# Expert stages: the hidden rows transposed by a DMA instead of TensorE, with deeper buffers and a longer lead

## The chip, the core and the metric

The kernel runs on one core of one Trainium2 chip. The metric is device time in microseconds of that core for one whole execution, lower is better. A core has TensorE (PE, its weight loads listed apart as PEld), VectorE (DVE), ScalarE (ACT), GpSimd (POOL) and SyncE (SP); SP here only issues DMAs and waits.

## What is computed

Two layers of gated cross-attention followed by a routed mixture of experts, on 2,048 tokens of 256 features. The change touches only the expert stages, which are, per layer:

```python
def _expert_stack(x, W1, b1, W2, b2):
    h = jax.nn.gelu(jnp.einsum('btd,edf->ebtf', x, W1) + b1[:, None, None, :], approximate=False)
    return jnp.einsum('ebtf,efd->ebtd', h, W2) + b2[:, None, None, :]
# layer 0: 15 routed experts, top 3 of a softmax; a shared expert is computed elsewhere
weights = jax.nn.softmax(x @ gW + gb, axis=-1)
topv, topi = jax.lax.top_k(weights, TOP_K)
router_enc = jnp.einsum('ebtd,bte->btd', router_out, gated)
# layer 1: 8 experts, top 2
x = x + jnp.tanh(g_ffn[0]) * _L0_ffn_ref(_layernorm(x), ...)
x = x + jnp.tanh(g_ffn[1]) * _L1_ffn_ref(_layernorm(x), ...)
```

Features are 256 wide, the hidden rows 512 wide.

## The kernel before

The program is a chain of stages, each a block in which every engine runs its own instruction list in order: attention and gating, `route`, `experts`, `combine`, once for layer 0 and once for layer 1. `route` sorts the (token, expert) pairs into tiles of 128 rows that all belong to one expert. `experts` runs over these tiles: 62 in layer 0 and 39 in layer 1. All expert weights lie in SBUF already, as pairs of f16 numbers (a high and a low part), so each product is three f16 matmuls: high by high, high by low, low by high.

For one tile t the work is, in order:

- POOL gathers 128 token rows of 256 f32 into `xin` (`gather`, four buffers).
- PE turns them by two transposing matmuls (`turn_x`); ACT casts the high part `xh`, DVE subtracts to get the low part `xl`.
- PE multiplies by W1 (`hidden`, six matmuls of 512 columns) into the single PSUM buffer `ps_h`.
- DVE scales and adds the bias row (`bias_hidden`) into the single buffer `h_pre`; ACT applies Gelu (`active`) into `h`.
- PE turns the 128x512 hidden rows by four transposing f32 matmuls (`turn_h`, line 1118) into `ps_t`; ACT casts the high part `hh` (`hidden_high`), DVE subtracts for the low part `hl` (`hidden_low`).
- PE multiplies by W2 (`rows_out`, twelve matmuls of 256 columns); DVE adds the output bias (`keep`) into `y`, and POOL scatters the 128 rows to DRAM.

PE's list per turn of its loop is hidden(t+2), turn_h(t+1), rows_out(t), turn_x(t+4). DVE's is bias_hidden(t+2), hidden_low(t+1), keep(t), columns_low(t+4).

In layer 0 the first bias row of each tile's expert is not kept in SBUF. SP loads it by a broadcasting DMA of 256 KB into one of three buffers `b1` (line 1071). SP's list holds nothing else in this stage: it reads the tile's expert number, waits until `bias_hidden` of three tiles earlier has freed the buffer, and issues. In layer 1 (`streamed` is false) all bias rows lie in SBUF and SP has no work in the stage.

Of the kernel before, what the change touches and what calls it, by code (L numbers as in the profile page):

```python
# [22 lines left out]
F32 = mybir.dt.float32  # L23
# [84 lines left out]
class Build:  # L108
# [918 lines left out]
    def experts(self, L):  # L1027
# [4 lines left out]
        streamed = shared > 0  # L1032
        pre = f"l{L}_e_"
        sem = lambda name: self.sem(pre + name)
        with ExitStack() as tmp:
# [5 lines left out]
            hh, hl = sb("hh", [P, 2, HC, P], F16), sb("hl", [P, 2, HC, P], F16)  # L1041
            y = sb("y", [P, 2, D], F32)
# [8 lines left out]
            h_turned, hh_ready, hl_ready = sem("h_turned"), sem("hh_ready"), sem("hl_ready")  # L1051
            y_done, y_ready = sem("y_done"), sem("y_ready")
            x_in = self.x_in
            y_stored = [sem(f"y_stored{u}") for u in range(2)]
# [9 lines left out]
            if streamed:  # L1064
                @block.sync
                def _(sp):
                    for t in range(N):
                        e = sp.value_load(self.eid[0:1, t:t + 1], min_val=shared, max_val=n_exp - 1)
                        if t >= BB:
                            sp.wait_ge(h_biased, t - BB + 1)  # L1070
                        sp.dma_start(b1[:, t % BB, :], ins["biases0"][bass.ds(e, 1), 0:HID].broadcast_to([P, HID])).then_inc(b1_in[t % BB], 16)

            @block.gpsimd
            def _(pool):
                for n in range(N + 1):
                    if n + XB < N:
                        a = n + XB
                        pool.wait_ge(x_turned, a - XB + 1)
                        self.gather(a)
                    if n >= 1:  # L1080
                        c = n - 1
                        pool.wait_ge(y_ready, c + 1)
                        nc.gpsimd.indirect_dma_start(self.yg, bass.IndirectOffsetOnAxis(ap=self.dest_of_slot[:, c:c + 1], axis=0),  # L1083
                                                     y[:, c % 2, :], None).then_inc(y_stored[c % 2], 16)
                for u in range(2):
                    pool.wait_ge(y_stored[u], 16 * ((N + 1 - u) // 2))

            @block.tensor
            def _(pe):
# [13 lines left out]
                def hidden(t):  # L1103
                    pe.wait_ge(xl_ready, t + 1)
                    if t >= 1:
                        pe.wait_ge(h_biased, t)
                    for c in range(DC):
                        for part, w in ((xh, 0), (xh, 1), (xl, 0)):
                            mm = nc.tensor.matmul(ps_h[:], part[:, t % 2, c, :], weight(t, w, c * HID, HID),  # L1109
                                                  start=(c == 0 and part is xh and w == 0), stop=(c == DC - 1 and part is xl))  # L1110
                    mm.then_inc(h_done, 1)

                def turn_h(t):
                    pe.wait_ge(h_ready, t + 1)
                    if t >= 1:
                        pe.wait_ge(hl_ready, t)
                    for c in range(HC):
                        mm = nc.tensor.transpose(ps_t[:, c * P:(c + 1) * P], h[:, t % 2, c * P:(c + 1) * P], self.ident[:])  # L1118
                    mm.then_inc(h_turned, 1)

                def rows_out(t):
                    pe.wait_ge(hl_ready, t + 1)
                    if t >= 2:
                        pe.wait_ge(y_ready, t - 1)
                    for c in range(HC):
                        for part, w in ((hh, 0), (hh, 1), (hl, 0)):
                            mm = nc.tensor.matmul(ps_y[:, t % 2, 0:D], part[:, t % 2, c, :], weight(t, w, DC * HID + c * D, D),  # L1127
                                                  start=(c == 0 and part is hh and w == 0), stop=(c == HC - 1 and part is hl))
                    mm.then_inc(y_done, 1)
# [4 lines left out]
                for t in range(-2, N):  # L1134
                    if t + 2 < N:
                        hidden(t + 2)
                    if t + 3 < N:
                        e_of[t + 3] = pe.value_load(self.eid[0:1, t + 3:t + 4], min_val=shared, max_val=n_exp - 1)
                    if 0 <= t + 1 < N:
                        turn_h(t + 1)  # L1140
                    if t >= 0:
                        rows_out(t)
                    if t + 4 < N:
                        turn_x(t + 4)

            @block.scalar
            def _(act):
# [6 lines left out]
                def active(t):  # L1154
                    if t >= 2:
                        act.wait_ge(h_turned, t - 1)
# [11 lines left out]
                for t in range(-2, N):  # L1168
                    if 0 <= t + 1 < N:
                        hidden_high(t + 1)  # L1170
                    if t + 2 < N:
                        active(t + 2)
                    if t + 4 < N:
                        columns_high(t + 4)

            @block.vector
            def _(dve):
# [9 lines left out]
                def bias_hidden(t):  # L1187
# [6 lines left out]
                    nc.vector.scalar_tensor_tensor(out=h_pre[:], in0=ps_h[:], scalar=1.0 / WSCALE,  # L1194
# [3 lines left out]
                def hidden_low(t):  # L1198
                    dve.wait_ge(hh_ready, t + 1)
                    if t >= 2:  # L1200
                        dve.wait_ge(y_done, t - 1)
                    nc.vector.tensor_tensor(hl[:, t % 2].rearrange("p c t -> p (c t)"), ps_t[:], hh[:, t % 2].rearrange("p c t -> p (c t)"),  # L1202
                                            ALU.subtract).then_inc(hl_ready, 1)

                def keep(t):
                    dve.wait_ge(y_done, t + 1)
                    if t >= 2:
                        dve.wait_ge(y_stored[t % 2], 16 * (t // 2))
                    if streamed and t == 0:
                        dve.wait_ge(self.tables_in, 16)  # L1210
                    nc.vector.scalar_tensor_tensor(out=y[:, t % 2, :], in0=ps_y[:, t % 2, 0:D], scalar=1.0 / WSCALE, in1=out_bias_row(e_of[t]),  # L1211
# [6 lines left out]
                for t in range(-2, N):  # L1218
                    if t + 2 < N:
                        bias_hidden(t + 2)  # L1220
                    if 0 <= t + 1 < N:
                        hidden_low(t + 1)
                    if t >= 0:
                        keep(t)
                    if t + 4 < N:
                        columns_low(t + 4)
# [355 lines left out]
```

## Time and profile before

| what | us |
|---|---|
| median of three timed runs | 841.17 (839.01 to 849.39) |
| the profiled execution: its own time | 846.01 |
| the profiled execution: span of the trace | 844.3 |
| the expert stage of layer 0, from 269 | 211 |
| the expert stage of layer 1, from 687 | 134 |

Times inside the profile are microseconds from the start of the span. "Granted clock" (PEclk) is the share of its full clock that TensorE was allowed. An engine's list is in order, so an instruction that waits holds back all behind it.

### The profile page before, as it was taken

What the parts mean: (1) busy time and instruction counts of PE and PEld (TensorE: products, weight loads), DVE (VectorE), ACT (ScalarE), POOL (GpSimd) and SP (SyncE); (2) the same over time, 40 slices, a digit from 0 to 9 for tenths busy, and PEclk for the clock granted to TensorE, in tenths of its full rate; (3) what the DMA queues carried; (4) which work ended last, traced back from release to release, by engine and by line L of the source; (5) the groups of instructions that cost most, each with busy time, mean ns of one, the idle gap of its engine ahead of it and who ended that gap; (6) DMA issues with size and microseconds to landing.
All of it is one profiled execution on the core that took longest, in us unless ns stands there. A gap on an engine that the chain in (4) does not pass through costs nothing. (4 is left out here: it accounts for less than half of the span.)

```text
span 844.3 us, 17398 instructions
## 1 busy us (share of the span) xinstructions
PE 752.6 (89%) x5413; PEld 576.9 (68%) x5414; DVE 568.7 (67%) x1191; ACT 404.6 (48%) x833; POOL 388.5 (46%) x419
## 2 busy tenths in 40 slices
PE   3699999799997999999999889599999169999988
PEld 2578888556664777777777568388887137777766
DVE  2678888799862666666666444379998756666653
ACT  2166666466663444444444424176666124444434
POOL 2435564545545465655656300435453335565630
PEclk9999999989999999999999987799999579999999
DMA  5102222141335555555555282113323412222219
GB/s 168 53 27 94 94 89 90 61 151 50 127 125 154 150 159 161 165 159 161 159 161 161 85 251 75 50 32 107 112 95 95 161 39 70 82 82 81 84 57 299
DMA packets 53344, 96.59 MB, mean 114 GB/s; under 512 B 9382, under 2 KB 32298, under 8 KB 53132
## 3 DMA queue, kind: packets, MB, share of 16 engines
q1 hardware_dynamic: 43564, 69.00, 26.4%
q0 software_dynamic: 9696, 26.49, 9.3%
q8 instruction: 50, 0.82, 0.4%
q14 instruction: 34, 0.28, 0.1%
HBM read 75.88 MB, written 19.58 MB: 113 GB/s over the span
## 5 line engine op out<-in xcount | busy, mean ns | idle before, releaser
L1083 POOL DMA_INDIRECT expert_rows_out<-l_e_y,dest_of_slot x101 | 99.7, 987 | 124.4 <-DVE l_e_y L1211 124.4
L1127 PE MATMUL l_e_ps_y<-weights,l_e_hh 128*128 x808 | 137.9, 273 | 0.4 <-DVE l_e_hl L1202 0.4
L1164 ACT CAST l_e_hh<-l_e_ps_t 128x512 f16<-128x512 f32 x101 | 59.1, 585 | 137.6 <-PE l_e_ps_t L1118 137.6
L1109 PE MATMUL l_e_ps_h<-weights,l_e_xh 128*128 x404 | 121.8, 384 | 2.9 <-DVE l_e_h_pre L1194 2.1
L787 POOL DMA_INDIRECT l_xin<-rows_normalised,row_of_slot x101 | 99.0, 981 | 42.4 <-issue 36.7
L1127 PE MATMUL l_e_ps_y<-weights,l_e_hl 128*128 x404 | 110.1, 273 | 0.0
L1202 DVE TENSOR_TENSOR l_e_hl<-l_e_ps_t,l_e_hh 128x512 f16<-128x512 f32 x101 | 69.8, 691 | 32.5 <-ACT l_e_hh L1164 32.5
L1127 PEld LDWEIGHTS l_e_ps_y<-weights,l_e_hh 128*128 128x128 f16 x808 | 79.0, 98 | 9.1 <-issue 0.9
L622 PE MATMUL l_ps_ta<-l_vals,weights 128*128 128x102 f32 (+1 forms) x640 | 78.0, 277 | 0.0
L1109 PE MATMUL l_e_ps_h<-weights,l_e_xl 128*128 x202 | 77.5, 384 | 0.0
L622 PEld LDWEIGHTS l_ps_ta<-l_vals,weights 128*128 128x128 f32 (+1 forms) x640 | 74.1, 192 | 0.2
L525 POOL TENSOR_TENSOR rstd<-rstd,neg_half 128x1 f32<-128x1 f32 x32 | 21.3, 666 | 113.6 <-DVE rstd L687 106.1
L1158 ACT ACTIVATE l_e_h<-l_e_h_pre 128x512 f32<-128x512 f32 x101 | 63.9, 633 | 6.2 <-DVE l_e_h_pre L1194 6.2
L1152 ACT CAST l_e_xh<-l_e_ps_x 128x256 f16<-128x256 f32 x101 | 37.4, 372 | 60.4 <-PE l_e_ps_x L1100 60.4
L1194 DVE SCALAR_TENSOR_TENSOR l_e_h_pre<-l_e_ps_h,l_e_b 128x512 f32<-128x512 f32 x62 | 42.9, 691 | 31.5 <-PE l_e_ps_h L1109 31.5
L1479 POOL TENSOR_TENSOR d_hl<-d_h,d_hh 128x512 f16<-128x512 f32 x32 | 44.0, 1375 | 43.7 <-ACT d_hh L1456 43.6
L1118 PEld LDWEIGHTS l_e_ps_t<-ident,l_e_h 128*128 128x128 f32 x404 | 50.4, 141 | 19.8 <-ACT l_e_h L1158 0.9
L714 DVE TENSOR_REDUCE l_smax<-l_ps_s 128x16 f32<-128x1232 f32 x32 | 45.8, 1430 | 24.7 <-PE l_ps_s L549 24.7
L1118 PE MATMUL l_e_ps_t<-ident,l_e_h 128*128 128x128 f32 x404 | 60.6, 273 | 0.4 <-DVE l_e_hl L1202 0.4
L1109 PEld LDWEIGHTS l_e_ps_h<-weights,l_e_xh 128*128 128x128 f16 x404 | 39.6, 98 | 30.4 <-issue 5.3
L1184 DVE TENSOR_TENSOR l_e_xl<-l_e_ps_x,l_e_xh 128x256 f16<-128x256 f32 x101 | 42.7, 424 | 19.4 <-ACT l_e_xh L1152 12.7
L1411 PE MATMUL d_ps_h<-xt_all,weights 128*128 128x512 f16 x192 | 48.6, 392 | 1.1 <-PEq L442 1.1
(212 smaller groups left out, 1566.1 us busy)
## 6 DMA issues: line engine op xcount, KB each, us to landing
weights<-in_weights SPq DMA_DIRECT2D x32, 512.0 KB, 3.7
l_e_b<-in_biases SPq DMA_DIRECT2D x62, 256.0 KB, 3.4
d_stage<-in_weights SPq DMA_DIRECT2D x18, 512.0 KB, 4.0
weights<-expert_rows_out SPq DMA_DIRECT2D x16, 384.0 KB, 5.8
rows_normalised<-l_rows_n SPq DMA_DIRECT2D x32, 128.0 KB, 1.7
weights<-expert_rows_out SPq DMA_DIRECT2D x16, 256.0 KB, 6.3
weights<-in_biases SPq DMA_DIRECT2D x1, 3072.0 KB, 10.0
x_all<-in_x SPq DMA_DIRECT2D x4, 512.0 KB, 7.4
```

The lines of the kernel that those rows point to most:

```text
L622: mm = nc.tensor.matmul(ps_av[:, w0:w0 + VW, :].rearrange("p h e -> p (h e)"), probs_t[0:chunk_rows(c), c, :], vals[0:chunk_rows(c), n // ...
L714: nc.vector.tensor_reduce(smax[:, a % 2], scores, AX_X, ALU.max).then_inc(smax_done, 1)
L787: self.nc.gpsimd.indirect_dma_start(self.xin[:, a % XB, :], None, self.xd, bass.IndirectOffsetOnAxis(ap=self.row_of_slot[:, a:a + 1], axis ...
L1083: nc.gpsimd.indirect_dma_start(self.yg, bass.IndirectOffsetOnAxis(ap=self.dest_of_slot[:, c:c + 1], axis=0), y[:, c % 2, :], None).then_in ...
L1109: mm = nc.tensor.matmul(ps_h[:], part[:, t % 2, c, :], weight(t, w, c * HID, HID), start=(c == 0 and part is xh and w == 0), stop=(c == DC ...
L1118: mm = nc.tensor.transpose(ps_t[:, c * P:(c + 1) * P], h[:, t % 2, c * P:(c + 1) * P], self.ident[:])
L1127: mm = nc.tensor.matmul(ps_y[:, t % 2, 0:D], part[:, t % 2, c, :], weight(t, w, DC * HID + c * D, D), start=(c == 0 and part is hh and w = ...
L1158: nc.scalar.activation(h[:, t % 2, :], h_pre[:], ACT.Gelu).then_inc(h_ready, 1)
L1164: nc.scalar.copy(hh[:, t % 2].rearrange("p c t -> p (c t)"), ps_t[:]).then_inc(hh_ready, 1)
L1202: nc.vector.tensor_tensor(hl[:, t % 2].rearrange("p c t -> p (c t)"), ps_t[:], hh[:, t % 2].rearrange("p c t -> p (c t)"), ALU.subtract).t ...
L1411: mm = nc.tensor.matmul(self.ps_h[:, i % 2, :], weight(i, w, c * HID + hc * P, P), b.xt[:, part, c, g * GROUP * P:(g + 1) * GROUP * P], st ...
L1479: self.nc.gpsimd.tensor_tensor(self.hl[:, i % self.HB, :], self.h[:, i % 2, :], self.hh[:, i % self.HB, :], ALU.subtract).then_inc(self.hl ...
```

## The change

Three things change in `experts`, for both layers.

1. `turn_h` goes from PE. ACT casts the high part from `h` in SBUF, DVE subtracts there, and both parts lie side by side in `h_parts` (128 rows of 1,024 f16). SP then issues one transposing DMA per tile into `h_t`, and `rows_out` reads its stationary operand from there. On DVE `hidden_low(a-1)` still stands behind `bias_hidden(a)`.
2. PE runs `hidden` four tiles ahead of `rows_out` instead of two. `ps_h` has two buffers, `h_t` four, `h_parts` three, `y` three. POOL issues the gather of tile c+9 ahead of the scatter of tile c (before: tile c+5 ahead of it).
3. SP's list in layer 0 is now turn_h(t), then the bias row of tile t+3, in turn. Three bias rows are issued ahead of the loop.

The core of the diff:

```diff
+        LEAD, HT, HB, YB = 4, 4, 3, 3
-            hh, hl = sb("hh", [P, 2, HC, P], F16), sb("hl", [P, 2, HC, P], F16)
-            y = sb("y", [P, 2, D], F32)
+            h_parts, h_t = sb("h_parts", [P, HB, 2, HID], F16), sb("h_t", [P, HT, 2, HC, P], F16)
+            y = sb("y", [P, YB, D], F32)
-            ps_x, ps_h, ps_t, ps_y = psb("ps_x", [P, 2, 512]), psb("ps_h", [P, HID]), psb("ps_t", [P, HID]), psb("ps_y", [P, 2, 512])
+            ps_x, ps_h, ps_y = psb("ps_x", [P, 2, 512]), psb("ps_h", [P, 2, HID]), psb("ps_y", [P, 2, 512])
-            if streamed:
-                @block.sync
-                def _(sp):
-                    for t in range(N):
-                        e = sp.value_load(self.eid[0:1, t:t + 1], min_val=shared, max_val=n_exp - 1)
-                        if t >= BB:
-                            sp.wait_ge(h_biased, t - BB + 1)
-                        sp.dma_start(b1[:, t % BB, :], ins["biases0"][bass.ds(e, 1), 0:HID].broadcast_to([P, HID])).then_inc(b1_in[t % BB], 16)
+            @block.sync
+            def _(sp):
+                def turn_h(t):
+                    sp.wait_ge(hl_ready, t + 1)
+                    if t >= HT:
+                        sp.wait_ge(y_done, t - HT + 1)
+                    sp.dma_start_transpose(h_t[:, t % HT].rearrange("p w c t -> p (w c) t"),
+                                           h_parts[:, t % HB].rearrange("p w n -> p (w n)")).then_inc(h_turned[t % HT], 16)
+
+                def bias_in(t):
+                    e = sp.value_load(self.eid[0:1, t:t + 1], min_val=shared, max_val=n_exp - 1)
+                    if t >= BB:
+                        sp.wait_ge(h_biased, t - BB + 1)
+                    sp.dma_start(b1[:, t % BB, :], ins["biases0"][bass.ds(e, 1), 0:HID].broadcast_to([P, HID])).then_inc(b1_in[t % BB], 16)
+
+                if streamed:
+                    for t in range(BB):
+                        bias_in(t)
+                for t in range(N):
+                    turn_h(t)
+                    if streamed and t + BB < N:
+                        bias_in(t + BB)
-                for n in range(N + 1):
-                    if n + XB < N:
-                        a = n + XB
+                for a in range(XB, N + XB + LEAD + 1):
+                    if a < N:
                         pool.wait_ge(x_turned, a - XB + 1)
                         self.gather(a)
-                    if n >= 1:
-                        c = n - 1
+                    if a >= XB + LEAD + 1:
+                        c = a - XB - LEAD - 1
                         pool.wait_ge(y_ready, c + 1)
-                def turn_h(t):
-                    pe.wait_ge(h_ready, t + 1)
-                    if t >= 1:
-                        pe.wait_ge(hl_ready, t)
-                    for c in range(HC):
-                        mm = nc.tensor.transpose(ps_t[:, c * P:(c + 1) * P], h[:, t % 2, c * P:(c + 1) * P], self.ident[:])
-                    mm.then_inc(h_turned, 1)
-
                 def rows_out(t):
-                    pe.wait_ge(hl_ready, t + 1)
+                    pe.wait_ge(h_turned[t % HT], 16 * (t // HT) + 16)
                 def hidden_high(t):
-                    act.wait_ge(h_turned, t + 1)
-                    if t >= 2:
-                        act.wait_ge(y_done, t - 1)
-                    nc.scalar.copy(hh[:, t % 2].rearrange("p c t -> p (c t)"), ps_t[:]).then_inc(hh_ready, 1)
+                    act.wait_ge(h_ready, t + 1)
+                    if t >= HB:
+                        act.wait_ge(h_turned[(t - HB) % HT], 16 * ((t - HB) // HT) + 16)
+                    nc.scalar.copy(h_parts[:, t % HB, 0, :], h[:, t % 2, :]).then_inc(hh_ready, 1)
-                for t in range(-2, N):
-                    if 0 <= t + 1 < N:
-                        hidden_high(t + 1)
-                    if t + 2 < N:
-                        active(t + 2)
-                    if t + 4 < N:
-                        columns_high(t + 4)
+                for a in range(N):
+                    active(a)
+                    if a + 2 < N:
+                        columns_high(a + 2)
+                    hidden_high(a)
-                for t in range(-2, N):
-                    if t + 2 < N:
-                        bias_hidden(t + 2)
-                    if 0 <= t + 1 < N:
-                        hidden_low(t + 1)
+                for t in range(-LEAD, N):
+                    a = t + LEAD
+                    if a < N:
+                        bias_hidden(a)
+                    if 1 <= a <= N:
+                        hidden_low(a - 1)
                     if t >= 0:
                         keep(t)
-                    if t + 4 < N:
-                        columns_low(t + 4)
+                    if a + 2 < N:
+                        columns_low(a + 2)
```

PE's list before, in the middle of layer 0's tiles: the end of one `hidden`, `turn_h`, and the start of `rows_out`.

```order
L1109 MATMUL l_e_ps_h<-weights,l_e_xl 128x512
L1138 TENSOR_LOAD expert_of_tile
L1118 MATMUL l_e_ps_t<-ident,l_e_h 128x128 x4
L1127 MATMUL l_e_ps_y<-weights,l_e_hh 128x256
```

The same place in PE's list after the change.

```order
L1124 MATMUL l_e_ps_h<-weights,l_e_xl 128x512
L1146 TENSOR_LOAD expert_of_tile
L1134 MATMUL l_e_ps_y<-weights,l_e_h_t 128x256
```

The four transposing matmuls between `hidden` and `rows_out` are gone, and nothing stands in their place.

SP's list before, in the middle of layer 0's tiles (ISA rows are register and wait instructions; a wait stands in brackets), two bias rows long.

```order
L1068 TENSOR_LOAD expert_of_tile
L1068 ISA x2
L1071 ISA [waits l0_e_h_biased]
L1071 DMA l_e_b<-in_biases 128x512
L1068 TENSOR_LOAD expert_of_tile
```

SP's list at the same place after the change, from one transposing DMA to the next.

```order
L1072 DMA_TRANSPOSE l_e_h_t<-l_e_h_parts 128x8x128 [waits l0_e_y_done,l0_e_hl_ready]
L1076 TENSOR_LOAD expert_of_tile
L1076 ISA x2
L1079 ISA [waits l0_e_h_biased]
L1079 DMA l_e_b<-in_biases 128x512
L1072 DMA_TRANSPOSE l_e_h_t<-l_e_h_parts 128x8x128 [waits l0_e_y_done,l0_e_hl_ready]
```

Each bias row now stands behind a transposing DMA that itself waits for DVE's `hidden_low`.

DVE's list after the change at that place: the low part of the tile before stands behind the bias of the next.

```order
L1198 SCALAR_TENSOR_TENSOR l_e_h_pre<-l_e_ps_h,l_e_b 128x512 [waits l0_e_b1_in2,l0_e_h_ready,l0_e_h_done]
L1204 TENSOR_TENSOR l_e_h_parts<-l_e_h,l_e_h_parts 128x512 [waits l0_e_hh_ready]
L1213 ISA [waits l0_e_y_stored1,l0_e_y_done]
L1213 SCALAR_TENSOR_TENSOR l_e_y<-l_e_ps_y,xt_all 128x256
L1188 TENSOR_TENSOR l_e_xl<-l_e_ps_x,l_e_xh 128x256 [waits l0_e_h_done,l0_e_xh_ready]
```

The order of DVE's four passes is that of before; their operands have moved from PSUM to SBUF in the second of them.

## Rows read from the trace of the kernel before

**Rows 1.** The stages: busy time of each engine per stretch, granted clock, DMA.

```profile
core 0: us, PE busy (x) PEld busy (x) DVE busy (x) ACT busy (x) POOL busy (x), PEclk, DMA share, GB/s
269.00:480.00 211.00, 206.42 (x1488) 151.78 (x1488) 138.25 (x248) 92.09 (x186) 117.03 (x120) 0.99 0.51 153
687.00:821.00 134.00, 129.67 (x936) 95.72 (x936) 86.91 (x156) 57.86 (x117) 74.21 (x76) 0.99 0.24 76
```

**Rows 2.** The same view, of the steady middles of layer 0 and layer 1.

```profile
281.00:470.00 189.00, 188.00 (x1373) 139.59 (x1372) 127.22 (x229) 84.87 (x171) 111.08 (x114) 1.00 0.52 158
...
697.00:812.00 115.00, 115.00 (x850) 86.51 (x849) 78.66 (x142) 52.91 (x107) 66.64 (x68) 1.00 0.24 79
```

**Rows 3.** Timeline of PE over one tile: start, duration, engine, line, instructions merged.

```profile
331.02 0.60 PE L1118 MATMUL l_e_ps_t<-ident,l_e_h 128*128 128x128 f32 x4
...
331.46 0.38 PE L1127 MATMUL l_e_ps_y<-weights,l_e_hh 128*128 x2
...
332.77 0.38 PE L1100 MATMUL l_e_ps_x<-ident,l_xin 128*128 128x128 f32 x2
...
332.99 0.59 PE L1109 MATMUL l_e_ps_h<-weights,l_e_xh 128*128 x2
...
334.28 0.60 PE L1118 MATMUL l_e_ps_t<-ident,l_e_h 128*128 128x128 f32 x4
```

**Rows 4.** The page, groups of instructions: the transposing matmuls that go, all tiles.

```profile
L1118 PE MATMUL l_e_ps_t<-ident,l_e_h 128*128 128x128 f32 x404 | 60.6, 273 | 0.4 <-DVE l_e_hl L1202 0.4
```

**Rows 5.** The bias loads of line 1071: durations min/median/max, time to landing.

```profile
L1071 SPq DMA_DIRECT2D l_e_b<-in_biases x62: 337/338/357, 269.0 to 464.3; - x62
...
DMA to landing us min/median/max: 3.2/3.4/5.0
```

**Rows 6.** Timeline of SP: the first and third bias load, and one in steady state.

```profile
269.04 0.36 SPq L1071 DMA_DIRECT2D l_e_b<-in_biases  x1
...
271.27 0.34 SPq L1071 DMA_DIRECT2D l_e_b<-in_biases  x1
...
332.09 0.34 SPq L1071 DMA_DIRECT2D l_e_b<-in_biases  x1
```

**Rows 7.** Timeline of DVE and ACT over the same tile.

```profile
331.22 0.69 DVE L1194 SCALAR_TENSOR_TENSOR l_e_h_pre<-l_e_ps_h,l_e_b 128x512 f32<-128x512 f32 x1 [0.47 <-PE l_e_ps_h L1109]
...
331.66 0.58 ACT L1164 CAST l_e_hh<-l_e_ps_t 128x512 f16<-128x512 f32 x1 [1.36 <-PE l_e_ps_t L1118]
...
332.14 0.63 ACT L1158 ACTIVATE l_e_h<-l_e_h_pre 128x512 f32<-128x512 f32 x1
332.27 0.69 DVE L1202 TENSOR_TENSOR l_e_hl<-l_e_ps_t,l_e_hh 128x512 f16<-128x512 f32 x1 [0.36 <-ACT l_e_hh L1164]
...
333.09 0.42 DVE L1211 SCALAR_TENSOR_TENSOR l_e_y<-l_e_ps_y,xt_all 128x256 f32<-128x256 f32 x1
...
333.59 0.42 DVE L1184 TENSOR_TENSOR l_e_xl<-l_e_ps_x,l_e_xh 128x256 f16<-128x256 f32 x1
```

**Rows 8.** Timeline, attention stage: a DVE pass from SBUF to SBUF, 1,024 wide.

```profile
561.95 1.22 DVE L725 SCALAR_TENSOR_TENSOR weights<-weights 128x1024 f16<-128x1024 f32 x1
```

**Rows 9.** Timeline of POOL: one scatter and one gather of the same tile turn.

```profile
330.30 0.99 POOL L1083 DMA_INDIRECT expert_rows_out<-l_e_y,dest_of_slot  x1 [1.00 <-DVE l_e_y L1211]
...
331.59 0.97 POOL L787 DMA_INDIRECT l_xin<-rows_normalised,row_of_slot  x1 [0.30 <-issue]
```

**Rows 10.** The page, DMA issues: size and median time to landing.

```profile
l_e_b<-in_biases SPq DMA_DIRECT2D x62, 256.0 KB, 3.4
...
rows_normalised<-l_rows_n SPq DMA_DIRECT2D x32, 128.0 KB, 1.7
```

**Rows 11.** Timeline of PE at the end of layer 0's tiles.

```profile
475.35 0.38 PE L1127 MATMUL l_e_ps_y<-weights,l_e_hh 128*128 x2
...
476.56 0.27 PE L1127 MATMUL l_e_ps_y<-weights,l_e_hl 128*128 x1
...
477.00 0.46 PE L1127 MATMUL l_e_ps_y<-weights,l_e_hh 128*128 x2 [0.18 <-DVE l_e_hl L1202]
```

More of the change, by code:

```diff
@@ L1082, in _ @@
                         pool.wait_ge(y_ready, c + 1)
                         nc.gpsimd.indirect_dma_start(self.yg, bass.IndirectOffsetOnAxis(ap=self.dest_of_slot[:, c:c + 1], axis=0),
-                                                     y[:, c % 2, :], None).then_inc(y_stored[c % 2], 16)
-                for u in range(2):
-                    pool.wait_ge(y_stored[u], 16 * ((N + 1 - u) // 2))
+                                                     y[:, c % YB, :], None).then_inc(y_stored[c % YB], 16)
@@ L1088, in _ @@
+                for u in range(YB):
+                    pool.wait_ge(y_stored[u], 16 * ((N + YB - 1 - u) // YB))
             @block.tensor
@@ L1125, in rows_out @@
                     for c in range(HC):
-                        for part, w in ((hh, 0), (hh, 1), (hl, 0)):
-                            mm = nc.tensor.matmul(ps_y[:, t % 2, 0:D], part[:, t % 2, c, :], weight(t, w, DC * HID + c * D, D),
-                                                  start=(c == 0 and part is hh and w == 0), stop=(c == HC - 1 and part is hl))
+                        for part, w in ((0, 0), (0, 1), (1, 0)):
+                            mm = nc.tensor.matmul(ps_y[:, t % 2, 0:D], h_t[:, t % HT, part, c, :], weight(t, w, DC * HID + c * D, D),
+                                                  start=(c == 0 and part == 0 and w == 0), stop=(c == HC - 1 and part == 1))
                     mm.then_inc(y_done, 1)
@@ L1133, in _ @@
                 turn_x(1)
-                for t in range(-2, N):
-                    if t + 2 < N:
-                        hidden(t + 2)
-                    if t + 3 < N:
-                        e_of[t + 3] = pe.value_load(self.eid[0:1, t + 3:t + 4], min_val=shared, max_val=n_exp - 1)
-                    if 0 <= t + 1 < N:
-                        turn_h(t + 1)
+                for t in range(-LEAD, N):
+                    a = t + LEAD
+                    if a < N:
+                        hidden(a)
+                    if a + 1 < N:
+                        e_of[a + 1] = pe.value_load(self.eid[0:1, a + 1:a + 2], min_val=shared, max_val=n_exp - 1)
                     if t >= 0:
                         rows_out(t)
-                    if t + 4 < N:
-                        turn_x(t + 4)
+                    if a + 2 < N:
+                        turn_x(a + 2)
             @block.scalar
@@ L1193, in bias_hidden @@
                         dve.wait_ge(b1_in[t % BB], 16 * (t // BB) + 16)
-                    nc.vector.scalar_tensor_tensor(out=h_pre[:], in0=ps_h[:], scalar=1.0 / WSCALE,
+                    nc.vector.scalar_tensor_tensor(out=h_pre[:], in0=ps_h[:, t % 2, :], scalar=1.0 / WSCALE,
                                                    in1=b1[:, t % BB, :] if streamed else bias_row(e_of[t], 0, HID),
@@ L1217, in _ @@
                 columns_low(1)
-                for t in range(-2, N):
-                    if t + 2 < N:
-                        bias_hidden(t + 2)
-                    if 0 <= t + 1 < N:
-                        hidden_low(t + 1)
+                for t in range(-LEAD, N):
+                    a = t + LEAD
+                    if a < N:
+                        bias_hidden(a)
+                    if 1 <= a <= N:
+                        hidden_low(a - 1)
                     if t >= 0:
                         keep(t)
-                    if t + 4 < N:
-                        columns_low(t + 4)
+                    if a + 2 < N:
+                        columns_low(a + 2)
         self.gather_ctx.close()
```

23 lines of the change are left out of this document (11 added, 12 removed).

## Prediction

> **What bounds the kernel now.** I read the busy time by stretch first, since the change touches two stages only. The expert stages fill 211 us and 134 us of the 844.3 us span [rows 1]. In their steady middles PE is busy 188.00 of 189.00 us and 115.00 of 115.00 us at a granted clock of 1.00 (the level of 2.4 GHz), while DVE has a third of its time free and DMA runs at a share of 0.52 in layer 0 and 0.24 in layer 1 [rows 2]. So PE's own work sets the pace, and nothing is waited for.
>
> The timeline of PE gives the price of a tile. I measure from the start of one group to the start of the next, since matmul durations overlap. From one `turn_h` to the next, 334.28 - 331.02 = 3.26 us; of this `turn_h` takes 331.46 - 331.02 = 0.44, `rows_out` 332.77 - 331.46 = 1.31, `turn_x` 0.22 and `hidden` 334.28 - 332.99 = 1.29 us [rows 3]. There are 404 / 4 = 101 tiles [rows 4], of which 62 are layer 0's (one bias load each) [rows 5] and 39 layer 1's.
>
> **The part that goes.** Without `turn_h` PE needs 3.26 - 0.44 = 2.82 us a tile. Over 101 tiles that is 44.4 us, the most that the change can give. (The busy column shows 60.6 us for these matmuls [rows 4]; it counts overlaps, so I don't use it.) The question is whether everything else can run at 2.82 us.
>
> **The other engines.** POOL needs two steps a tile, each 1.29 us from issue to issue (331.59 - 330.30), so 2.58 us: under 2.82 us [rows 9]. DVE: 0.69 (bias), 0.42 and 0.42 stay [rows 7]. The low part now has both operands in SBUF; its price lies between half of a 1,024-wide SBUF pass, 0.61 us [rows 8], and today's 0.69, and I take 0.65. That is 2.18 us in all. ACT: 0.58, 0.63 and a cast of the rows under 0.4, about 1.6 us. None of them binds.
>
> **The wait that is added.** Before, SP's list in layer 0 held bias loads alone, and a load was issued 332.09 - 331.91 = 0.18 us after the bias pass three tiles earlier had ended [rows 6, 7]. Landing takes 3.4 us [rows 5] and three tiles are 9.8 us, so it was never late. Now the load for tile t+3 stands in SP's list behind the transposing DMA of tile t, which waits for the low part of tile t, and that pass stands on DVE behind the bias pass of tile t+1. So the load for t+3 leaves only after the bias pass of t+1, and must land before the bias pass of t+3: two tiles, not three. The chain from the start of one bias pass to the start of the one two tiles later is
>
> - bias pass of t+1: 0.69 [rows 7]
> - low part of t: 0.65, as above
> - DVE to SP: 0.18 [rows 6, 7]
> - SP busy with the transposing DMA: T, unknown
> - expert number and registers: two bias loads follow 2.23 us apart over two steps (269.04 to 271.27), so 1.11 each, less the 0.34 of the issue itself: 0.77 [rows 6, 5]
> - issue to landing: 3.4 [rows 5]
> - what the load loses in the same queue behind the transposing DMA: q, unknown
>
> which sums to 5.69 + T + q. With x = T + q a tile of layer 0 takes 5.69/2 + x/2 = 2.845 + x/2 us. What is queued behind the waiting bias pass on DVE is the low part, `keep` and the low columns, thus SP, POOL and PE: the whole pipeline takes the pace of this chain. At x = 0.83 it is no faster than today.
>
> **How large x is.** The trace has no transposing DMA. From below, T is the 0.34 us of a plain issue of SP [rows 5], and q nothing. From above: POOL spends 0.99 us on an indirect transfer of 128 rows [rows 9], 7.7 ns a piece; the transposing DMA cuts 256 KB into 1,024 pieces of 256 B (128 rows of 8), so 7.9 us. Between ends this far apart I take the geometric mean, 1.6 us. For q, the data time: layer 1's tile moves 256 KB by 1 KB rows in a DMA share of 0.24 of 3.26 us [rows 2], 0.78 us for 256 pieces on 16 engines, 49 ns a piece. A piece of 256 B costs between a quarter of it and the same, so 1,024 pieces take 0.78 to 3.1 us, and 1.6 in the middle. Most of that passes while SP is busy and during the 0.77 us behind it; I leave q = 0.3 and get x = 1.9.
>
> **Layer 0.** 2.845 + 0.95 = 3.80 us a tile, 0.54 more than today; for 62 tiles +33 us.
>
> **Layer 1.** There is no bias load in SP's list, so only T itself and the transfer's landing count. `rows_out` follows `hidden` by four tiles, 11.3 us at 2.82. The chain between them is the bias pass 0.69, one whole tile until the next bias pass has ended (2.8; Gelu's 0.63 and the high part's 0.6 pass beneath it), the low part 0.65, 0.18, T 1.6, landing 3.4: 9.3 us, which fits. `h_parts` comes round in three tiles, 8.5 us, and is held for 0.6 (high part), 1.6 (the rest of that tile), 0.65, 0.18, 1.6 and 3.4, 8.0 us: that fits barely. I take the full gain: 39 x 0.44 = -17 us. If the landing is 5.0 us, the slowest of today's loads [rows 5], the buffer is held for 9.6 us and a third of the excess of 1.1 comes back on each tile, +14 us: the cover is thin.
>
> **Ends of the stages.** At the end of layer 0 PE waits 0.3 us between the last two `rows_out` (476.56 to 477.00, less the 0.11 of a matmul) [rows 11]. After the change the last `rows_out` needs the whole chain from the last `hidden`: 0.4 + 0.69 + 0.63 + 0.6 + 0.65 + 0.18 + 1.6 + 3.4 = 8.2 us, of which three `rows_out` cover 3.9. That is 4 us more per stage, and the first tiles differ little: +8 us for both.
>
> **The other edits.** Gathers leave earlier, and a third `y` buffer and a second `ps_h` buffer take waits away that hardly exist (PE was never idle): nothing gained by themselves. They are hidden under PE; without this cover the gathers' 3.4 us or so of landing would show, as 0.6 us a tile at most.
>
> **The sum** is +33 - 17 + 8 = +24 us against the profiled execution's 846.0, so 870. The median of the timed runs shown is 841.2; the same sum on it gives 865. In general the sum is 31x - 35, so it is zero at x = 1.1.
>
> **A rule weighed.** The rows only bound the data time of a transposing DMA, 0.78 to 3.1 us a tile. The Trainium skill, "DMA: Bandwidth & Descriptors", section "Latency and other measured facts", gives an effective 261 GB/s for it, which would be an estimated 1.0 us for 256 KB, in the lower part of those bounds. By that page q would be nothing, and the sum 9 us smaller, 856. No row here shows it.
>
> **The rivals.**
>
> Cheap issue, faster. If SP spends on a transposing DMA what it spends on a plain one, x = 0.34: layer 0 runs at 3.02 us a tile, -15; layer 1 -17; ends +8; -24 us, so 817. It speaks for this that SP's 0.34 us is the same for every one of 62 loads [rows 5]; against it, that no such load is cut into 1,024 pieces. It decides for "faster" below x = 0.58, where the sum reaches -17 us.
>
> The change that does nothing. With x from 0.6 to 1.3 what PE gives up in layer 1 and what layer 0 loses cancel: -16 to +5 us, about 835.
>
> The DMA engines become the bound. Layer 0's tile already needs 0.52 x 3.26 = 1.7 us of all engines [rows 2]. With 2.6 us for the transposed pieces that is 4.3 us a tile, +64 us; layer 1 has 0.78 + 2.6 = 3.4 us, +5; with the ends 919. With the upper bound of 3.1 it is 975. Against it: it needs that a 256 B piece costs nearly a 1 KB one.
>
> Blocks one after the other. If each 128x128 block of the eight is turned only when the one before has landed, at the 1.7 us of the shortest landing of a tile-sized transfer [rows 10], a tile takes 13.6 us and the kernel gains 101 x 10.3 = 1,040 us, so 1,880. Nothing in the trace speaks for such a serial transfer; the plain ones overlap. The Trainium skill, "VectorE: DVE Perf Modes", section "The three transpose paths", gives 1,309 ns for one 128x128 block by DMA; eight in series would be an estimated 10.5 us a tile, 1,570 us in all. The trace can't show it.
>
> **How the numbers follow.** The chain through SP with x from 1.3 to 2.8: 0.45, and its own range is 846 to 893 us. Cheap issue 0.22. Cancelling 0.15. DMA engines 0.14. Serial blocks 0.04. Two per cent, 17 us, is about what a measurement of this kernel tells from no change. Of the 0.45 about 0.13 lies below x = 1.7 and so within 2%. That gives slower 0.32 + 0.14 + 0.04 = 0.50, within 2% 0.13 + 0.15 = 0.28 less a little at its lower edge, faster 0.22 and that little. The range of 815 to 930 leaves out the cost of the DMA bound's upper half and the serial blocks (about 0.1) and a small part below.
>
> **What would show it.** In the profile after: SP's transposing DMA near 1.6 us (decides T); DVE's bias pass of layer 0 waiting for the bias load, never so before; tiles of layer 0 near 3.8 us and of layer 1 near 2.8 us apart; PE idle in layer 0 behind `h_t` or the low columns; some 4 us of idle PE at each stage's end. It would be wrong if SP's issue is short, if ACT's high part waits for `h_t` (landing over 5 us), or if the DMA share goes to 0.9 and over.

## The result and the profile after

The changed kernel takes 866.67 us in the median (862.56 to 868.47, four runs), the kernel before 842.67 us in the runs beside it. The ratio is 1.027 with a 95% interval of 1.023 to 1.031: slower. The profiled execution took 862.56 us, its span is 860.9 us, 16.6 more than the 844.3 of before.

| | before, us | after, us |
|---|---|---|
| layer 0's expert stage, first `hidden` to last `keep` | 270.4 to 479.1: 208.7 | 269.8 to 515.5: 245.7 |
| layer 1's expert stage, the same | 688.9 to 819.8: 130.9 | 721.8 to 836.2: 114.4 |

Layer 0 lost 37.0 us, layer 1 gained 16.5 us. Together that is 20.5 us. The spans differ by 3.9 less; that part lies outside the stages that were changed, and one execution against another doesn't settle it.

Here is the view of busy time by stretch for the kernel after, of the middle of layer 0's tiles and then of layer 1's, with the columns of [rows 1].

```profile
300.00:490.00 190.00, 152.45 (x967) 92.34 (x965) 99.37 (x194) 67.88 (x145) 95.89 (x97) 0.99 0.95 202
...
735.00:815.00 80.00, 80.00 (x571) 56.27 (x569) 60.77 (x116) 43.00 (x86) 62.40 (x57) 1.00 0.98 185
```

In [rows 2] PE was busy 188.00 of 189.00 us in layer 0. Now it is busy 152.45 of 190.00 us: it has stopped being the bound. In layer 1 it is still busy all the time. The DMA share is near 1 in both, also in layer 1, where PE waits for nothing.

The waits of the kernel after in the same stretch of layer 0 (who waited for whom, total us, times, longest):

```profile
ACT l_e_h L1164 <- DVE l_e_h_pre L1198: 123.0, 49, 4.9
POOL expert_rows_out L1098 <- DVE l_e_y L1213: 78.2, 45, 4.0
DVE l_e_h_pre L1198 <- DMA l_e_b<-in_biases: 76.8, 42, 4.1
PEld l_e_ps_h L1124 <- issue: 46.2, 45, 3.2
PE l_e_ps_h L1124 <- DVE l_e_xl L1188: 35.6, 39, 3.0
```

The third row is the one the others lead back to: DVE's bias pass waits for its bias load 42 times, which it never did before. ACT's Gelu waits for this pass. Behind it on DVE stand `keep`, for which POOL waits, and the low columns, for which PE waits. The fourth row, idle time of PE's weight loads, has no releaser in the view. SP's own wait in 150 us of layer 0 is for the low part of the hidden rows, which also stands behind the bias pass:

```profile
SPq L1072 <- DVE l_e_h_parts L1204: 44.4, 35, 3.5
```

The lines of SP's transposing DMA, its register work and its bias load after (durations in ns, min/median/max), answering to [rows 5], and the two landings, first of the transposing DMA, then of the bias load:

```profile
L1072 SPq DMA_TRANSPOSE l_e_h_t<-l_e_h_parts x101: 1232/1247/1980, 276.3 to 831.0; - x101
...
DMA to landing us min/median/max: 2.7/3.8/6.9
```

```profile
L1076 SPq TENSOR_LOAD <-expert_of_tile x62: 266/518/827, 267.3 to 503.2; - x62
L1076 SPq FUSED_REGOPS  x62: 152/159/181, 267.8 to 503.6; - x62
```

```profile
DMA to landing us min/median/max: 3.3/3.8/6.2
```

And the timeline of DVE and SP over the chain in layer 0, as in [rows 6, 7]:

```profile
349.42 0.69 DVE L1198 SCALAR_TENSOR_TENSOR l_e_h_pre<-l_e_ps_h,l_e_b 128x512 f32<-128x512 f32 x1 [1.39 <-DMA l_e_b<-in_biases]
...
350.03 0.68 DVE L1204 TENSOR_TENSOR l_e_h_parts<-l_e_h,l_e_h_parts 128x512 f16<-128x512 f32 x1
...
350.74 1.24 SPq L1072 DMA_TRANSPOSE l_e_h_t<-l_e_h_parts  x1
...
353.08 0.35 SPq L1079 DMA_DIRECT2D l_e_b<-in_biases  x1
...
358.78 0.69 DVE L1198 SCALAR_TENSOR_TENSOR l_e_h_pre<-l_e_ps_h,l_e_b 128x512 f32<-128x512 f32 x1 [3.37 <-DMA l_e_b<-in_biases]
```

Read it downwards: bias pass at 349.42, low part 0.61 later, SP's transposing DMA 0.71 after that, the bias load 2.34 after that (1.24 for the DMA instruction, 1.10 for the expert's number), and the bias pass that needs this load, two tiles on. On this turn it came late, at 358.78; over all 62 tiles bias passes run from 272.6 to 507.6 us, 3.85 us apart.

The same steps averaged over 45 tiles of the middle are 0.61, 0.73 and 2.31 us, and 4.23 us from the issue of the load to the start of its bias pass. They sum to 7.88 us over two tiles, 3.94 each. From the 11th to the 57th bias pass, without the fast start, the passes are 3.93 us apart. So the chain accounts for the whole pace.

### The profile page after: what moved, and what is told of

Same layout as the page of the kernel before. It is cut to its first block and busy times, and to the rows that moved or that the text cites. A ratio compares the mean times of both kernels' runs of the same rounds, so it can differ in the third digit from the quotient of the medians.

```text
span 860.9 us, 16583 instructions
## 1 busy us (share of the span) xinstructions
PE 722.1 (84%) x5010; PEld 522.8 (61%) x5010; DVE 553.7 (64%) x1191; ACT 401.1 (47%) x833; POOL 396.3 (46%) x419
## 5 line engine op out<-in xcount | busy, mean ns | idle before, releaser
L1134 PE MATMUL l_e_ps_y<-weights,l_e_h_t 128*128 x1212 | 151.0, 274 | 5.8 <-DVE l_e_y L1213 2.3
L1134 PEld LDWEIGHTS l_e_ps_y<-weights,l_e_h_t 128*128 128x128 f16 x1212 | 113.0, 98 | 55.7 <-issue 33.2
L787 POOL DMA_INDIRECT l_xin<-rows_normalised,row_of_slot x101 | 106.9, 1058 | 48.2 <-issue 33.7
L1204 DVE TENSOR_TENSOR l_e_h_parts<-l_e_h,l_e_h_parts 128x512 f16<-128x512 f32 x101 | 68.8, 681 | 0.8 <-ACT l_e_h_parts L1170 0.8
L1170 ACT CAST l_e_h_parts<-l_e_h 128x512 f16<-128x512 f32 x101 | 62.6, 620 | 0.2
L718 DVE TENSOR_TENSOR weights<-l_ps_s,l_smax 128x1232 f32<-128x1232 f32 x32 | 46.0, 1436 | 0.6
L549 PE MATMUL l_ps_s<-l_keys_bd,l_q_t 64*128 64x308 f32 x256 | 42.7, 453 | 4.2 <-DVE weights L718 3.6
L509 POOL TENSOR_SCALAR l_xn<-x_all,mean,rstd 128x256 f32<-128x256 f32 x32 | 39.2, 1225 | 14.8 <-PE l_ps_tx L594 7.7
```

What stands on the lines that cost most here:

```text
L718: nc.vector.tensor_tensor(probs[:, a % 2].rearrange("p (q h) k -> p q h k", q=NQ), scores, smax[:, a % 2].unsqueeze(3).broadcast_to([P, NQ ...
L787: self.nc.gpsimd.indirect_dma_start(self.xin[:, a % XB, :], None, self.xd, bass.IndirectOffsetOnAxis(ap=self.row_of_slot[:, a:a + 1], axis ...
L1134: mm = nc.tensor.matmul(ps_y[:, t % 2, 0:D], h_t[:, t % HT, part, c, :], weight(t, w, DC * HID + c * D, D), start=(c == 0 and part == 0 an ...
L1170: nc.scalar.copy(h_parts[:, t % HB, 0, :], h[:, t % 2, :]).then_inc(hh_ready, 1)
L1204: nc.vector.tensor_tensor(h_parts[:, t % HB, 1, :], h[:, t % 2, :], h_parts[:, t % HB, 0, :], ALU.subtract).then_inc(hl_ready, 1)
```

## The experiments

Two theories were set against each other. A: the chain through SP sets layer 0's pace. B: the DMA engines do, since their share is 0.95. Each run is given as the ratio to runs of the kernel before on the same chip, with its 95% interval. "Spacing" is the distance of the bias passes of layer 0, (start of the last - start of the first) / 61. The first passes come faster, so this lies a little under the pace of the middle: 3.85 against 3.93 in the changed kernel. In layer 1, where PE binds at 2.82 us, the same measure gives 2.76. The kernel before took 842.67, 847.31, 846.58 and 844.94 us in the groups of runs compared here, so medians of different groups can be held against each other to some 5 us only.

| run | median us | ratio | spacing us |
|---|---|---|---|
| the kernel before | 842.67 | 1 | 3.28 |
| the changed kernel | 866.67 | 1.027 (1.023 to 1.031) | 3.85 |
| load ahead of the transposing DMA | 814.97 | 0.959 (0.953 to 0.965) | 3.04 |
| one more number read | 887.50 | 1.045 (1.038 to 1.052) | 4.23 |
| a quarter of the bias bytes | 849.90 | 1.006 (1.001 to 1.010) | 3.60 |
| load ahead, a quarter of the bytes | 806.84 | 0.951 (0.946 to 0.956) | 2.92 |
| layer 1 alone changed | 828.91 | 0.978 (0.972 to 0.983) | 3.31 |
| load ahead, four bias buffers | 814.09 | 0.963 (0.957 to 0.969) | 2.99 |
| four bias buffers, order as changed | 814.12 | 0.963 (0.956 to 0.969) | 3.03 |
| PE turns, all else changed | 841.00 | 0.991 (0.988 to 0.994) | 3.19 |
| bias loads issued by ScalarE | 837.29 | 0.990 (0.984 to 0.995) | 3.31 |
| load ahead, four `h_parts` | 814.10 | 0.966 (0.959 to 0.974) | 2.98 |

### The load ahead of the transposing DMA

```diff
                 for t in range(N):
-                    turn_h(t)
                     if streamed and t + BB < N:
                         bias_in(t + BB)
+                    turn_h(t)
```

> In SP's list of layer 0 the bias load of tile t+3 stands ahead of the transposing DMA of tile t instead of behind it, so it leaves one tile earlier; nothing else changes. Theory A (the chain through SP sets layer 0's pace): the chain of about 7.5 us now spans three tiles, 2.5 us each, under PE's 2.82, so layer 0 falls from 3.76 to about 2.85 us a tile, 62 x 0.9 = 56 us less than the changed kernel: about 811 us. Theory B (the DMA engines set it: their share was 0.95 in layer 0): 0.95 x 3.76 = 3.57 us of all engines a tile stay, so 62 x 0.19 = 12 us less at most: about 855 us, and the share goes to 0.98 or more.

814.97 us. One moved line takes 52 us off the changed kernel and makes it 4.1% faster than the kernel before. Theory A had said 811, theory B 855. The stretch of layer 0, with the columns of [rows 1]:

```profile
300.00:450.00 150.00, 140.68 (x969) 92.67 (x968) 99.79 (x196) 69.58 (x147) 101.23 (x96) 1.00 1.14 256
```

The DMA share rose from 0.95 to 1.14 and the rate from 202 to 256 GB/s. So the 0.95 had not been a limit, and with transposing DMAs in flight the share is no measure of how full the engines are, as it goes over one. Theory B falls. But spacing stands at 3.04 us (3.10 in the middle), not at PE's 2.82, and the bias pass still waits for its load:

```profile
DVE l_e_h_pre L1198 <- DMA l_e_b<-in_biases: 44.5, 42, 2.5
```

That is 1 us each time where it was 1.8. What is left over is taken up below, behind the runs with more buffers.

### One more number read on SP

```diff
                     turn_h(t)
                     if streamed and t + BB < N:
+                        sp.value_load(self.eid[0:1, t:t + 1], min_val=shared, max_val=n_exp - 1)
                         bias_in(t + BB)
```

> One more read of the expert number on SP between the transposing DMA and the bias load (0.5 us for the read, 0.2 for the registers). Theory A: the chain grows by 0.7 us, a tile of layer 0 by 0.35, 62 x 0.35 = 22 us more than the changed kernel: about 888 us. Theory B: SP has time to spare, so the time stays near 867 us.

887.50 us and a spacing of 4.23, 0.38 us more than the changed kernel's 3.85. Theory A had said 888 us and 0.35. On SP the time from the transposing DMA to the load grew from 2.31 to 3.08 us, by 0.77, and it comes back at half its length on each tile, as a chain over two tiles must give. The bias pass waits 2.2 us each time for its load (150 us of layer 0):

```profile
ACT l_e_h L1165 <- DVE l_e_h_pre L1199: 99.4, 35, 4.1
DVE l_e_h_pre L1199 <- DMA l_e_b<-in_biases: 71.2, 33, 3.4
```

### A quarter of the bias bytes

```diff
-                    sp.dma_start(b1[:, t % BB, :], ins["biases0"][bass.ds(e, 1), 0:HID].broadcast_to([P, HID])).then_inc(b1_in[t % BB], 16)
+                    sp.dma_start(b1[:, t % BB, 0:HID // 4], ins["biases0"][bass.ds(e, 1), 0:HID // 4].broadcast_to([P, HID // 4])).then_inc(b1_in[t % BB], 16)
```

The bias pass reads these 128 columns four times.

> The bias load moves a quarter of its bytes (128 of 512 columns, used four times over, so the biases of the other columns are not the right ones), the order of SP's list stays that of the changed kernel. It takes three quarters of 0.92 us, 0.7 us of all DMA engines, off a tile of layer 0. Theory A: only what the landing gets shorter counts, from 3.8 to perhaps 2.5 us, so 1.3/2 = 0.65 us a tile, -40 us: about 827 us, with the bias pass still waiting for the load. Theory B: 3.57 - 0.7 = 2.87 us a tile, -55 us: about 812 us.

849.90 us: both theories had promised too much, 827 and 812. The page of this run says why for A:

```profile
l_e_b<-in_biases SPq DMA_DIRECT2D x62, 64.0 KB, 3.5
```

With a quarter of the bytes the load lands in 3.5 us instead of 3.8 in the median. Most of a landing is not data, and I had guessed 2.5. On average over the middle the time from the load's issue to its bias pass falls from 4.23 to 3.68 us, and the chain then sums to 7.35 us, 3.67 a tile; the passes of the middle are 3.66 apart. B needed the spacing at 2.87; it is 3.60. So the bytes count only through the landing, for 17 us in all, and the chain still binds: the bias pass waits for the load 51 times.

### Both

The order of the first run with the load of the third.

> Both edits: the load ahead of the transposing DMA, and a quarter of its bytes (the biases of three quarters of the columns are not the right ones). Theory A: PE's 2.82 us a tile in both layers, as with the swap alone, about 811 us. Theory B: 2.87 us a tile, about 812 us, so 40 us or more under the swap alone.

806.84 us, 8 us under the first run, spacing 2.92. Here the bytes do matter a little: part of what is left above 2.82 us is traffic. A had said 811 for this and B at least 40 us less than the first run.

### Layer 1 alone changed

Layer 0 calls the expert stage of the kernel before, layer 1 the changed one.

```diff
-            b.experts(L)
+            b.experts_two_ahead(L) if L == 0 else b.experts(L)
```

> Layer 0 keeps the expert stage of the kernel before, layer 1 has the changed one, so SP's list holds no bias load beside the transposing DMA anywhere. Theory A: layer 1 alone gains 39 x 0.44 = 17 us, less 4 us for a longer end, so 13 us under before: a ratio of 0.985. Rival: the transposing DMA costs as such, also where no bias load waits behind it; then layer 1 gains nothing or loses, a ratio of 1.00 or more.

828.91 us, ratio 0.978 where 0.985 was expected. Layer 1's stage takes 114.5 us (689.2 to 803.7), 16.4 less than before. Its 39 bias passes and its last `keep`, with the first and last start:

```profile
L1401 DVE SCALAR_TENSOR_TENSOR l_e_h_pre<-l_e_ps_h,weights x39: 690/692/692, 690.9 to 795.9; 128x512 f32<-128x512 f32 x39
```

```profile
L1416 DVE SCALAR_TENSOR_TENSOR l_e_y<-l_e_ps_y,weights x39: 415/425/426, 702.1 to 803.3; 128x256 f32<-128x256 f32 x39
```

A transposing DMA as such costs nothing in layer 1: where no bias load stands behind it, nearly the whole of `turn_h` is won, 16.4 of 17.2 us. The 4 us that I had taken off for a longer end did not come.

### Four bias buffers, in either order

The first of these has the swapped order as well. To make room both have three buffers of transposed rows instead of four.

```diff
-        LEAD, HT, HB, YB = 4, 4, 3, 3
+        LEAD, HT, HB, YB = 4, 3, 3, 3
-            BB = 3
+            BB = 4
```

> The order of the changed kernel, with four bias buffers (and three of transposed rows). Theory A: what counts is the number of tiles over which the chain spreads, and that is three here as in the swapped run, so about 3.04 us a tile and 815 us. Rival: the swap helped because the load no longer stands directly behind a transposing DMA in the queue; then this one stays near 867 us.

814.12 us, the same as with the swap. With a fourth buffer the load stands where it stood, directly behind the transposing DMA, but the chain has three tiles instead of two. So what the swap gave was the third tile, not another place in the queue. (Both runs sit at the limit that is told below, so a small effect of the place could hide there.)

> The swapped order, and four bias buffers instead of three (to make room, three buffers of transposed rows instead of four). A bias load now has four tiles of time, so even a landing of 4.6 us under load (the swapped run) is early enough: theory A has layer 0 at PE's 2.82 to 2.85 us a tile instead of 3.04, 12 us under the swapped run, about 803 us. If the DMA engines cannot carry more than the swapped run asks of them, layer 0 stays at 3.04 us and the time at 815 us.

814.09 us, not 803: my expectation failed. The bias load has four tiles now and the bias pass no longer waits for it. In its place stands the last of these rows; the one above it is the ordinary wait for PE's product, short as before:

```profile
DVE l_e_h_pre L1198 <- PE l_e_ps_h L1124: 23.7, 48, 0.7
ACT l_e_h_parts L1170 <- DMA l_e_h_t<-l_e_h_parts: 21.6, 25, 2.4
```

ScalarE's cast waits for the transposing DMA of three tiles earlier to free its buffer. That DMA was late for another reason. Here are the low parts of two tiles, and SP:

```profile
354.92 0.72 DVE L1204 TENSOR_TENSOR l_e_h_parts<-l_e_h,l_e_h_parts 128x512 f16<-128x512 f32 x1
355.95 0.35 SPq L1079 DMA_DIRECT2D l_e_b<-in_biases  x1
356.42 2.18 SPq L1072 DMA_TRANSPOSE l_e_h_t<-l_e_h_parts  x1
357.75 0.72 DVE L1204 TENSOR_TENSOR l_e_h_parts<-l_e_h,l_e_h_parts 128x512 f16<-128x512 f32 x1
359.80 0.35 SPq L1079 DMA_DIRECT2D l_e_b<-in_biases  x1
360.25 1.38 SPq L1072 DMA_TRANSPOSE l_e_h_t<-l_e_h_parts  x1
```

The second low part is done at 358.47, and its transposing DMA starts only at 360.25. In between SP ends the DMA before, reads the number and issues a load: it is never free.

### The swap with four buffers of high and low parts

```diff
-        LEAD, HT, HB, YB = 4, 4, 3, 3
+        LEAD, HT, HB, YB = 4, 3, 4, 3
```

> The swapped order, with four buffers of the row-wise high and low parts and three of the transposed ones (swapped run: three and four). With four bias buffers the trace had ScalarE's cast waiting for the transposing DMA of three tiles earlier (21.6 us in 150). If that buffer is what holds layer 0 above 2.82 us, this run falls under the 815 us of the swapped run by up to 8 us; if the bias load's landing is, it stays there.

814.10 us: no gain either. The cast's wait is gone and the wait for the bias load is back (150 us of layer 0):

```profile
DVE l_e_h_pre L1198 <- DMA l_e_b<-in_biases: 42.2, 43, 2.2
```

Whichever of the two buffers is deepened, the other transfer is the late one. SP's own waits in 150 us of layer 0 tell why, in the swapped run and in this one:

```profile
SPq L1072 <- DVE l_e_h_parts L1204: 1.3, 6, 0.3
```

```profile
SPq L1072 <- DVE l_e_h_parts L1204: 1.2, 5, 0.3
```

It was 44.4 us in the changed kernel. If the gaps between SP's instructions are added up in the same 150 us, each less the shortest gap seen at its place, SP stands free for 3.9 us in the swapped run, 1.5 with four bias buffers and 3.9 here, against 45.0 in the changed kernel. So SP's list is full, and its work per tile is the pace: about 3.0 us, namely 1.4 to 1.5 us on average for the transposing DMA, some 1.1 for the number, 0.35 for the load and the small gaps. Another buffer takes nothing off that. This is read from the traces; no run here takes work off SP in the swapped order, which would test it. Both buffers at once were not tried: each of these runs paid for its buffer with one of `h_t`.

### The bias loads issued by ScalarE

```diff
                 for a in range(N):
                     active(a)
+                    if streamed and a + BB < N:
+                        bias_in(a + BB)
                     if a + 2 < N:
                         columns_high(a + 2)
```

> The bias loads are issued by ScalarE, on its own queue, right behind the Gelu of three tiles earlier; SP's list holds the transposing DMAs alone. Theory A: the chain of a load is now bias pass 0.7, Gelu 0.6, about 1.1 us for number and issue, landing 4 to 5, 7 us over three tiles, 2.4 us each, under PE's 2.82, and no load stands behind a transposing DMA in a queue; ScalarE itself has 1.6 + 1.1 = 2.7 us of work a tile. Layer 0 at 2.85 us a tile if only the queue mattered, 8 to 12 us under the swapped run, about 805 us. If what the loads and transposes take from each other in the DMA engines matters, it stays at the 815 us of the swapped run; if ScalarE's issue costs it more than 1.2 us, it is slower than that.

837.29 us, 22 us worse than the swap. SP now has room: it stands free for 38.9 of 150 us. Two other things are seen. The load lands much later, though it is on a queue of its own (the page, DMA issues):

```profile
l_e_b<-in_biases ACTq DMA_DIRECT2D x62, 256.0 KB, 5.6
```

5.6 us against the 3.8 of the changed kernel, and against 4.2 in the swapped run with four bias buffers, whose DMA share (1.14) is that of this run (1.13). But the bias pass waits for it only 5 times, 3.5 us in all, so this is not where the time goes. ScalarE, which now reads numbers and issues in between, gives its casts late; this is the wait in 150 us of layer 0 that shows it:

```profile
DVE l_e_xl L1186 <- ACT l_e_xh L1147: 30.2, 42, 1.0
```

So a queue of its own does not keep a load clear of the transposing DMA. This is in line with the Trainium skill, "DMA: Bandwidth & Descriptors", section "Issuing engines are not separate DMA queues": transfers of all issuing engines interleave on the same 16 DMA engines, and issuing from several saves only the sequencer's time.

### PE turns the hidden rows, all else as changed

`turn_h` is back on PE, behind `hidden(a)`, with the lead of four, two `ps_h`, three `y`, four buffers for the turned parts and the earlier gathers.

```diff
                         hidden(a)
+                    if 0 <= a - 1 < N:
+                        turn_h(a - 1)
                     if t >= 0:
                         rows_out(t)
```

> Everything of the change but the transposing DMA: PE turns the hidden rows as before, with the lead of four tiles, the deeper buffers, the earlier gathers. Both theories: PE has its 3.26 us a tile back and nothing else waits, so the ratio to before is 1.00, within 0.5%; the longer lead costs at most 2 us at the ends of the stages.

841.00 us, ratio 0.991 with an interval of 0.988 to 0.994: a gain of 0.9%, small but clear, where I had said none within 0.5%. In its profiled execution PE's weight loads no longer wait for a gathered tile in layer 0, which before was this row:

```profile
PEld l_e_ps_x L1100 <- DMA l_xin<-rows_normalised,row_of_slot: 3.1, 8, 0.7
```

Layer 0's stage takes 205.8 us (271.2 to 477.0) against 208.7; PE in 150 us of it, with the columns of [rows 1]:

```profile
300.00:450.00 150.00, 150.00 (x1107) 112.74 (x1106) 102.67 (x184) 68.53 (x139) 90.15 (x93) 1.00 0.57 163
```

That is about 3 of the 8 us; where the rest lies, these traces do not show, and the span of the profiled execution (844.4 us) is no shorter than that of before. What the run does settle is the other way round: the deeper buffers and the longer lead are not what made the changed kernel slow. The 2.7% come with the transposing DMA and SP's list.

## Why the prediction was right, point by point

865 us was predicted and 866.67 measured (+24 us against before in both), and slower was the likeliest case. The mechanism was the one named: a bias load that had three tiles of time got two, because it was put behind an instruction that waits for the low part, and that stands behind the next bias pass. Its terms, though, were not all right.

- **What `turn_h` was worth.** 0.44 us a tile. In layer 1 PE's tile is now 2.82 us and the stage 16.5 us shorter; 17 was predicted. Right.
- **The chain.** Predicted 7.6 us over two tiles at x = 1.9, 3.80 us a tile; measured 3.93 in the middle of the stage, where the steps sum to 7.88. The swap, the fourth buffer, the dose and the quarter load each move it as the chain says. Its DVE part and the way to SP were 1.34 instead of 1.52.
- **Layer 0 as a whole.** It came out at +37.0 us, where the sum had +33 and half of the +8 for the ends. That match is luck too. At 0.67 us a tile over PE's 3.26, instead of 0.54, the pace alone is worth +41.5 us; the ends then gave 4.5 back instead of costing 4.
- **T, the transposing DMA on SP.** Predicted 1.6 as a geometric mean of 0.34 and 7.9; it is 1.25. Too large by 0.35 us.
- **The expert number behind it.** Predicted 0.77; it is 1.10 (353.08 less the end of the transposing DMA at 351.98). Too small by 0.33. These two errors cancel, which was luck. (On average over the middle the two together are 2.31; predicted 2.37.)
- **Landing and q.** 3.4 + 0.3 was predicted; 3.8 is the median, up to 6.2, and on average 4.23 us pass in the middle from the issue to the bias pass. The mean is what sets the pace, and it is 0.5 us more than was put in. The other value weighed, q at nothing, would have been further off.
- **The ends of the stages.** +8 us were predicted, 4 a stage. This term failed. In layer 1 the ends cost +0.7 (the stage is 16.5 us shorter, 39 x 0.44 is 17.2). PE waits once behind its last `hidden`, for 0.45 us:

```profile
832.37 2.98 PE L1134 MATMUL l_e_ps_y<-weights,l_e_h_t 128*128 x24 [0.45 <-DMA l_e_h_t<-l_e_h_parts]
```

I had counted three `rows_out` as cover; there are four before the last. And I had added T to the landing, but a landing is counted from the start of its DMA, so T is in it already. In layer 0 the wait is there, as three pieces:

```profile
506.19 1.52 PE L1134 MATMUL l_e_ps_y<-weights,l_e_h_t 128*128 x12 [0.54 <-DVE l_e_y L1213]
509.49 1.51 PE L1134 MATMUL l_e_ps_y<-weights,l_e_h_t 128*128 x12 [1.79 <-DVE l_e_y L1213]
511.83 3.13 PE L1134 MATMUL l_e_ps_y<-weights,l_e_h_t 128*128 x24 [0.83 <-DMA l_e_h_t<-l_e_h_parts]
```

But "the first tiles differ little" was wrong there: three bias loads were issued ahead, so the first three bias passes are 2.4 us apart and not 3.93 (272.57, 274.98, 277.36), and PE runs its four `hidden` in this time.
- **The other edits.** "Nothing gained by themselves" was wrong by 0.9%: I had passed over waits of PE for its gathers, of some 3 us in layer 0.
- **The thin cover in layer 1.** It held: in its middle PE is busy 80.00 of 80.00 us. As T is part of the landing, it was less thin than I had it.
- **SP's own time.** The prediction never summed it. At T = 1.25 it is under PE's 2.82 only by a hair (1.25 + 1.10 + 0.35 and the gaps), and it is what stops the swapped runs.
- **What would show it wrong.** One of the signs was badly chosen. The DMA share did go to 0.95, and the forecast held all the same; the swap ran at 1.14.

Of the rivals, the cheap issue at x = 0.34 is excluded by T = 1.25. The DMA engines as the bound of the changed kernel are excluded by the swap and the quarter load. (The 975 us that their upper bound was given comes to 969 on the basis of the 919 beside it.) The serial blocks are excluded too: all eight 128x128 blocks of a tile land in 3.8 us, not in 13.6. The 1,309 ns for one such block by DMA, which the Trainium skill gives ("VectorE: DVE Perf Modes", section "The three transpose paths"), cannot be a rate in series here: 3.8 us for eight are 0.48 each, with the fixed part of the landing in it.

## What to carry to other kernels

When a DMA is put into a queue's list, ask of each transfer behind it after which instruction it may now leave, and count the tiles between that and its use: a buffer count says little if the list takes a tile away. Where a wait and a prefetch share an in-order list, put the prefetch first; here one moved line is worth 52 us, and turns a change that costs 2.7% into one that gains 4.1%. Sum what the issuing engine has to do per tile as you would for any other engine: once the order was mended, SP was the slowest of them. A DMA share near one does not prove that DMA engines bind, so change the bytes or the order before believing it.

## What the runs showed of the hardware

- A transposing DMA of 256 KB (128 rows of 1,024 f16) holds SP for 1.25 us in the median, 3.7 times the 0.34 of a plain one, and lands in 3.8 us (2.7 to 6.9; the trace has the landing of 31 of the 101). In the swapped run 17 of layer 0's 62 held SP for more than 1.6 us, up to 2.97; in the changed kernel 5 did.
- A bias load of 64 KB lands in 3.5 us and one of 256 KB in 3.8 beside transposing DMAs, and in 4.2 where these follow faster (DMA share 1.14). Issued by ScalarE beside them it landed in 5.6 us.
- The DMA share of the profile reaches 1.14 when transposing DMAs overlap plain ones.
- Reading a number from SBUF on SP took 0.27 to 0.83 us, 0.52 in the median, in this stage.
- Still open: why SP's instructions take longer in the swapped runs. The transposing DMA took 1.47 us on average in layer 0 of the swapped run against 1.30 in the changed kernel. Traffic has a part in it (with a quarter of the bytes it is 1.41, and the spacing 2.92), but what stretches it wasn't separated.
